# Softmax row sums by adding DMA, output halves in another order, and ScalarE makes the first copy of the running maximum

## The edit

The additions of the row sums leave GpSimd's arithmetic: SyncE copies the first chunk of probabilities of a unit into `sums`, and GpSimd issues two adding DMAs for each later chunk. GpSimd then folds the four rows of `sums` into one, a unit later. The row sums are turned at the fourth step of a unit, ahead of that step's maxima, and both output halves are made at the second step of the next unit; the query projection goes from the second step to the fourth. The first tile of each running maximum is copied from PSUM by ScalarE. The last unit's sums are turned by TensorE and don't go through DRAM. Buffers share room (`ones`, `bo`, the turned sums).

```diff
+    def outputs(u, c):
+
+        if u == U + 1 and c < 2:
+            return (c,)
+        return (0, 1) if c == 1 and 3 <= u <= U else ()
...
-        if c == 1 and u + 1 < U:
+        if c == 3 and u + 1 < U:
             job(("q", *divmod(u + 1, NB)))
         if s < 3:
             job(("k", 0, s + 1))
         if u % NB == NB - 1 and u < U - 1:
             job(("k", u // NB + 1, c))
-        if c == 3 and 2 <= u < U + 2:
-            job(("out", u - 2, 0))
-        if c == 0 and 3 <= u < U + 3:
-            job(("out", u - 3, 1))
+        for half in outputs(u, c):
+            job(("out", u - 3, half))
+        if (u, c) == (U + 1, 2):
+            job(("sum", U - 1))
+        if s >= LAST_OUT:
+            job(("out", U - 1, s - LAST_OUT))
...
+            def wait_sums(eng, u, c, half):
+                if c == 0:
+                    eng.wait_ge(sums_begun, 16 * (u + 1))
+                else:
+                    eng.wait_ge(sums_added[half], 16 * (u * (CH - 1) + c))
+
             def probabilities_read(eng, c):
                 eng.wait_ge(pv_done, (U - 2) * CH + c + 1)
-                eng.wait_ge(summed, ((U - 2) * CH + c + 1) * 2)
+                for half in range(2):
+                    wait_sums(eng, U - 2, c, half)
+
+            def sums_half(half):
+                return sums[:, 2 * half:2 * half + 2, :]
...
+                    def begin_sums(u):
+                        sp.wait_ge(exp_done, 2 * u * CH + 2)
+                        if u >= 1:
+                            sp.wait_ge(folded, 2 * u)
+                        sp.dma_start(sums[:], prob[u % 2][:, 0:KPC, :]).then_inc(sums_begun, 16)
+
                     def move_sums(u):
                         sp.wait_ge(row_sums, 4 * u + 2)
-                        if u >= 1:
-                            sp.wait_ge(token_sums_loaded, 16 * u)
                         to = sum_rows.rearrange("(a i) (g t) -> i a g t", a=4, g=4)
                         for g in range(4):
                             sp.dma_start(to[:, :, g, :], group_sums[bass.ts(g, 32), :].rearrange("i (a t) -> i a t", a=4)
-                                         ).then_inc(group_sums_stored, 16)
-                        sp.wait_ge(group_sums_stored, 64 * (u + 1))
+                                         ).then_inc(sums_moved, 16)
+                        sp.wait_ge(sums_moved, 80 * u + 64)
                         if u >= 1:
                             sp.wait_ge(row_sums, 4 * u)
-                        sp.dma_start(token_sums[:], sum_rows).then_inc(token_sums_loaded, 16)
+                        sp.dma_start(token_sums[:], sum_rows).then_inc(sums_moved, 16)
...
+                        u, c = divmod(s - SUB, CH)
+                        if c == 0 and 0 <= u < U - 1:
+                            begin_sums(u)
                         u, c = divmod(s, CH)
-                        if c == 2 and 2 <= u < U + 2:
+                        if c == 3 and 2 <= u < U + 1:
                             move_sums(u - 2)
...
+                    def turn_last_sums():
+                        key = ("sum", U - 1)
+                        claim(key)
+                        pe.wait_ge(folded, 2 * (U - 1) + 1)
+                        for t in range(TPB):
+                            last = nc.tensor.transpose(bank(key)[:, bass.ts(t, P)], acc[:, bass.ts(t, P)], ident[:])
+                        last.then_inc(w_ready, 1)
...
+                        if c == 3 and u + 1 < U:
+                            project(0, *divmod(u + 1, NB))
                         if u < U:
                             score(u, c)
                         if c == 0 and 1 <= u <= U:
                             turn_top(u - 1)
-                        if c == 1 and u + 1 < U:
-                            project(0, *divmod(u + 1, NB))
                         if s < 3:
                             project(1, 0, s + 1)
                         if u % NB == NB - 1 and u < U - 1:
                             project(1, u // NB + 1, c)
-                        if c == 3 and u == U:
-                            project_out(u - 2, 0)
-                        if c == 0 and u == U + 1:
-                            project_out(u - 3, 1)
+                        if u == U + 1:
+                            for half in outputs(u, c):
+                                project_out(u - 3, half)
                         if 0 <= pu < U:
                             weigh(pu, pc)
                         if c == 0 and 1 <= u <= U:
                             spread_top(u - 1)
-                        if c == 3 and 2 <= u < U + 2 and u != U:
-                            project_out(u - 2, 0)
-                        if c == 0 and 3 <= u < U + 3 and u != U + 1:
-                            project_out(u - 3, 1)
+                        if u <= U:
+                            for half in outputs(u, c):
+                                project_out(u - 3, half)
+                        if (u, c) == (U + 1, 2):
+                            turn_last_sums()
+                        if s >= LAST_OUT:
+                            project_out(U - 1, s - LAST_OUT)
...
                             act.wait_ge(pv_done, (u - 2) * CH + c + 1)
-                            act.wait_ge(summed, ((u - 2) * CH + c + 1) * 2)
+                        if u >= 2:
+                            wait_sums(act, u - 2, c, half)
                         act.wait_ge(scored, n + 1)
+                        if c == 0 and half == 0:
+                            if u >= 1:
+                                act.wait_ge(maxed, KT * u)
+                            if u >= 2:
+                                act.wait_ge(w_ready, jobs["turn", u - 2] + 1)
+                            if u >= 3:
+                                act.wait_ge(row_sums, 4 * (u - 3) + 2)
+                            nc.scalar.activation(top[:, u % 2, :], psum_s[:, 0, :], ACT.Copy).then_inc(maxed, 1)
                         nc.scalar.activation(pair(u, c, half), psum_s[:, 2 * half:2 * half + 2, :],
                                              ACT.Copy).then_inc(kept, 1)
...
-                            if c == 0 and t == 0:
-                                nc.vector.tensor_copy(top[:, u % 2, :], psum_s[:, t, :]).then_inc(maxed, 1)
-                            else:
+                            if c > 0 or t > 0:
...
+                        turned = top[:, (u + 1) % 2, :]
+                        dve.wait_ge(folded, 2 * (u + 1))
+                        nc.vector.transpose(turned, acc[:]).then_inc(row_sums, 1)
                         dve.wait_ge(row_sums, 4 * u + 1)
                         if u >= 1:
-                            dve.wait_ge(group_sums_stored, 64 * u)
+                            dve.wait_ge(sums_moved, 80 * (u - 1) + 64)
                         nc.vector.tensor_reduce(group_sums[:].rearrange("p (a t) -> p t a", a=4),
-                                                acc_turned[:].rearrange("p (t a r) -> p t a r", t=TPB, a=4), AX.X,
+                                                turned.rearrange("p (t a r) -> p t a r", t=TPB, a=4), AX.X,
                                                 ALU.add).then_inc(row_sums, 1)
 
                     def invert_sums(u):
-                        dve.wait_ge(token_sums_loaded, 16 * (u + 1))
+                        dve.wait_ge(sums_moved, 80 * (u + 1))
                         nc.vector.tensor_reduce(rsum[:, u % 2, :], token_sums[:].rearrange("p (g t) -> p t g", g=4), AX.X,
                                                 ALU.add).then_inc(row_sums, 1)
                         dve.wait_ge(row_sums, 4 * u + 3)
                         nc.vector.reciprocal(rsum[:, u % 2, :], rsum[:, u % 2, :]).then_inc(row_sums, 1)
 
+                    def invert_last_sums():
+                        key, u = ("sum", U - 1), U - 1
+                        dve.wait_ge(w_ready, jobs[key] + 1)
+                        nc.vector.tensor_reduce(rsum[:, u % 2, :], bank(key).rearrange("p (t k) -> p t k", t=TPB), AX.X,
+                                                ALU.add).then_inc(w_free, 1)
+                        dve.wait_ge(w_free, jobs[key] + 1)
+                        nc.vector.reciprocal(rsum[:, u % 2, :], rsum[:, u % 2, :]).then_inc(row_sums, 1)
+
...
+                        if c == 3 and 2 <= u < U + 1:
+                            sum_groups(u - 2)
                         if u < U:
                             largest(u, c, 0)
                         if c == 0 and 1 <= u <= U:
                             row_max(u - 1)
+                        if c == 3 and u + 1 < U:
+                            project_lo(0, *divmod(u + 1, NB))
                         if u < U:
                             largest(u, c, 1)
-                        if c == 1 and u + 1 < U:
-                            project_lo(0, *divmod(u + 1, NB))
                         if s < 3:
                             project_lo(1, 0, s + 1)
```

(114 more changed lines are left out.)

2 lines of the change are left out of this document (removed).

## The computation

```python
q = x @ (wq_codes * scales) + bq      # k and v likewise
scores = jnp.einsum('bqhd,bkhd->bhqk', q, k) / sqrt(128)
attn = jax.nn.softmax(scores, axis=-1)
out = jnp.einsum('bhqk,bkhd->bqhd', attn, v).reshape(B, S, 16 * 128)
return out @ (wo_codes * scales) + bo
```

## The kernel as it stood

| | us |
|---|---|
| time, median of 3 | 2693.77 (2691.39 to 2694.98) |
| the profiled execution | 2695.6, its span 2693.8 |
| TensorE busy | 2562.2 (95%) |
| VectorE busy | 2153.8 (80%) |
| GpSimd busy | 2180.4 (81%) |
| ScalarE busy | 1669.6 (62%) |

### Profiler output for the unedited kernel

One profiled execution on the slowest core, in us unless ns is written; L12 is line 12 of the kernel. 1 busy time (PEld: TensorE's weight loads), 2 busy tenths in 40 slices (PEclk: granted clock), 3 DMA queues, 4 the chain that ended last, 5 costly groups with the idle time before them and its releaser, 6 DMA issues. The chain is left out here.

```text
span 2693.8 us, 32626 instructions
## 1 busy us (share of the span) xinstructions
PE 2562.2 (95%) x10837; PEld 1849.5 (69%) x10837; DVE 2153.8 (80%) x3080; ACT 1669.6 (62%) x1914; POOL 2180.4 (81%) x1109
## 2 busy tenths in 40 slices
PE   7986999799999999999999999999999999996998
PEld 2333776677777777777777777776777777764877
DVE  5767676588888888888888888888888888887365
ACT  2234232477767777776777677767767777775165
POOL 2543899299989998998899899889989998997466
PEclk9998999999999999999999999999999999998999
DMA  2002565100000000000000000000000000003721
GB/s 72 0 0 67 162 175 172 34 13 5 9 19 3 13 5 17 5 10 5 17 13 1 21 5 9 5 17 5 9 21 1 13 5 9 1 5 68 250 71 56
DMA packets 122488, 93.73 MB, mean 35 GB/s; under 512 B 55423, under 2 KB 110962, under 8 KB 122067
## 3 DMA queue, kind: packets, MB, share of 16 engines
q1 hardware_dynamic: 119346, 84.43, 11.1%
q0 software_dynamic: 2976, 7.22, 0.8%
HBM read 64.95 MB, written 27.56 MB: 34 GB/s over the span
## 5 line engine op out<-in xcount | busy, mean ns | idle before, releaser
L1940 DVE TENSOR_TENSOR at_top<-at_psum_s,at_top 128x512 f32<-128x512 f32 x960 | 662.0, 690 | 190.1 <-ACT at_prob L1847 166.9
L1847 ACT ACTIVATE at_prob<-at_psum_s 128x1024 f32<-128x1024 f32 x512 | 521.4, 1018 | 347.4 <-PE at_psum_s L883 347.4
L2079 POOL TENSOR_TENSOR at_p_lo<-at_prob,at_p_hi 128x1024 fp32r<-128x1024 f32 x256 | 616.3, 2408 | 4.7 <-PE at_psum_o L883 3.5
L1853 ACT ACTIVATE at_prob<-at_prob 128x1024 f32<-128x1024 f32 x512 | 538.5, 1052 | 109.0 <-DVE at_prob L1929 107.7
L1929 DVE TENSOR_TENSOR at_prob<-at_prob,at_psum_m 128x1024 f32<-128x1024 f32 x512 | 604.0, 1211 | 0.0
L2108 POOL TENSOR_TENSOR at_acc<-at_acc,at_prob 128x1024 f32<-128x1024 f32 x189 | 453.3, 2398 | 82.7 <-ACT at_prob L1853 71.1
L1772 PE MATMUL at_psum_o<-at_prob,at_v 128*128 128x512 f32 x1024 | 483.1, 594 | 7.6 <-issue 3.7
L2112 POOL TENSOR_TENSOR at_acc<-at_acc,at_prob 128x1024 f32<-128x1024 f32 x189 | 454.8, 2406 | 0.0
L881 PE MATMUL at_psum_s<-at_q_hi,sw_gate_up_hi 128*128 128x512 f32 x1024 | 402.6, 393 | 5.4 <-DVE sw_gate_up_lo L1921 5.4
L882 PE MATMUL at_psum_s<-at_q_lo,sw_gate_up_hi 128*128 128x512 f32 x1024 | 401.5, 392 | 0.0
L883 PE MATMUL at_psum_s<-at_q_hi,sw_gate_up_lo 128*128 128x512 f32 x1024 | 400.3, 391 | 0.0
(11 more groups left out here) (348 smaller groups left out, 4602.9 us busy)
## 6 DMA issues: line engine op xcount, KB each, us to landing
ef_gate_up<-in_ef_gate_up SPq DMA_DIRECT2D x8, 1024.0 KB, 13.3
at_wq_split<-lf_pieces SPq DMA_DIRECT2D x8, 512.0 KB, 2.9
at_wk_split<-lf_pieces SPq DMA_DIRECT2D x8, 512.0 KB, 3.4
at_wv_split<-lf_pieces SPq DMA_DIRECT2D x8, 512.0 KB, 3.0
at_wo_split<-lf_pieces SPq DMA_DIRECT2D x8, 512.0 KB, 3.7
at_sum_rows<-at_group_sums SPq DMA_DIRECT2D x256, 2.0 KB, 1.5
ef_down<-in_ef_down SPq DMA_DIRECT2D x8, 512.0 KB, 12.6
ef_rows_in<-ef_zeros SPq DMA_DIRECT2D x23, 128.5 KB, 6.8
```

Source lines behind the costliest of these rows:

```text
L1847: nc.scalar.activation(pair(u, c, half), psum_s[:, 2 * half:2 * half + 2, :], ACT.Copy).then_inc(kept, 1)
L1853: nc.scalar.activation(part, part, ACT.Exp, scale=SCALE).then_inc(exp_done, 1)
L1940: nc.vector.tensor_tensor(top[:, u % 2, :], psum_s[:, t, :], top[:, u % 2, :], ALU.max).then_inc(maxed, 1)
L2079: nc.gpsimd.tensor_tensor(p_lo[:, at, :], part, p_hi[:, at, :].bitcast(F32), ALU.subtract).then_inc(p_lo_ready, 1)
```

## On the chip

New time over old: 1.0166, so slower.

The changed kernel takes 2738.56 us (2736.74 to 2740.59), the kernel before 2694.38: a ratio of 1.0166, 95% interval 1.0148 to 1.0183. It is 44 us slower; the forecast was 2682 us and faster.

What follows compares the result with a forecast made beforehand. The prediction took TensorE to bound the kernel. From 2693.8 us it took off 9 (first copy), 2 (end) and 1 (GpSimd), giving 2682 us, range 2660 to 2765.

Steps and rivals of the forecast that it cites:

- TensorE sets the pace, and the change takes no matmul out: In the attention TensorE is busy 198.71 of 200 us (900 to 1100 us); no matmul is removed.
- only waits that were there could change: From 600 to 2450 us the change can win only TensorE's waiting: 16.1 us in 18 waits for VectorE's row maximum.
- 1.4 us of row sums: In each unit, row sums that now precede the last maxima; counted against the gain of ScalarE's first copy.
- ScalarE's first copy wins 9 us: At a unit's start VectorE is ready 0.7 us earlier, 18 times: 12.6 of 16.1 us, 9 kept after costs.
- The adding copies fit, narrowly, if a pair takes 5 to 6 us: Row sums by DMA: the chain of copies and folding takes about 26 us, against about 29 us per unit.
- the way to 2880 us: Adding pair 7.5 us, chain 32 us: GpSimd's low parts late, 64 units lose 3 us each; slower overall given 0.30.
- Freeing GpSimd wins 1 us: GpSimd gives up row-sum additions, but TensorE waited only 1.2 us for it: 1 us won at most.
- the end 2 us: At the kernel's end the last sums skip DRAM (VectorE waited 1.60 us), with one reduction fewer: about 2 us won.

## Review

### Why the prediction was wrong

The main cause of the 44 us: all output additions of a unit (its two halves) now stand together in VectorE's queue in the second step, just ahead of the subtraction that makes the low part of the next output, for which TensorE waits. With one of the two halves moved one step earlier, together with its projection and the inversion of the sums, the changed kernel took 2712.42 us instead of 2738.56: 26 of the 44 us. Both halves in the second step, put into the kernel before without the rest of the change, made that one about 15 us slower (2709.06 us, ratio 1.0049, 1.0032 to 1.0066), though mostly by another wait, as told below.

- **TensorE sets the pace, and the change takes no matmul out.** Right. From 900 to 1100 us it started 858 matmuls where it had started 884, at the same granted clock; the loss shows as operands that come late.
- **The failed step: only waits that were there could change.** The prediction took the 16.1 us that TensorE waited before the spreading of the maximum as the whole field, and priced the new order by 1.4 us of row sums. It had no term for the two output halves together in the second step, nor for the query projection that left it. In the trace before, the low part of the output was ready 0.3 us ahead of the matmul that needs it (0.28 in median over the units); a wait of nothing was a slack of 0.3 us. The change put 2.1 us in front of it where 0.75 us had stood, and TensorE then waited 32.4 us for it in 40 places. The distances between scores and weighing, summed over the units, grew by 35 us (6.8 to 41.7).
- **TensorE's own second step counts too.** The output projections of both halves take TensorE 1.43 us and the query projection 1.39 us (medians of the traces). In the changed kernel the one came into the second step and the other left it, so TensorE arrives no later at the weighing, while VectorE starts the low part 3.1 us after its last maxima instead of 1.9. An estimate from these numbers, less a slack of 0.2 us, is 1 us at each of 40 places, some 38 us; 35 were measured. With the halves apart VectorE is as early as before the change (1.8 us), but TensorE arrives about 0.7 us sooner: the estimate is some 15 us, and the distance was 18 us above the kernel before. With both halves in the second step of the kernel before, where the query projection had stayed, VectorE was 1.9 us later and TensorE 1.4 us, and only 3.6 us came before the weighing; 15.3 us came between scores, whose PSUM banks wait for VectorE's maxima. So the query projection's leaving seems to be part of this wait. That is argued and not shown: the changed kernel with only that projection put back wasn't run.
- **It was VectorE's queue, and then the banks.** With the additions behind the low part the wait fell from 30.5 to 2.6 us (600 to 2450 us), but the time only to 2725.54 us, since TensorE now waited 24.3 us for the two PSUM banks of the projections, both full until VectorE has added. With both halves in the first step it was 2720.46 us. Taking them apart left the least, 2712.42 us, with 16.7 us of the first wait and none listed of the second.
- **ScalarE's first copy wins 9 us.** Right for the kernel before, wrong in the sum. Alone in that kernel, it gave 8.3 us (2686.26 us, ratio 0.9972, 0.9961 to 0.9983). In the changed kernel it was worth 3.8 us, not clear of the noise (2742.36 us without it): there the wait for the row maximum was gone with either engine's copy (3.0 us with VectorE's), because the output addition that used to close the fourth step had moved; in the kernel before the move of the two halves alone took the distances ahead of the spreading from 19.1 to 3.6 us. Two parts of the change aimed at the same wait, and it could be won once.
- **The adding copies fit, narrowly, if a pair takes 5 to 6 us.** The outcome was right, the size was not. One copy landed in 5.3 us in median, but a pair took 7.7, which is the 7.5 us of the way to 2880 us. The chain was not 32 us long for all that: each half goes on when its own copy has landed, so that neighbouring pairs overlap, and from the plain copy to the end of the folding it took 30.1 us in median. It filled the unit, without a pause in any of 62. GpSimd stood in its waits (259.6 us), but its low parts were in time until the last unit. With the additions back on GpSimd, in the same order, the kernel took 2735.61 us instead of 2738.56: the copies cost about 3 us, not clear of the noise.
- **The size of one adding copy.** The Trainium skill, page "Collectives: The Full Stack", in the section on the bandwidth ceiling, says that the add of a reduce-scatter needs two source reads and a copy one. The trace agrees in direction, 5.3 us beside 3.0 for a plain copy of 512 KB, less than double; that copy went to DRAM and from SyncE's queue, so more than the add differs. The Trainium skill, page "DMA: Bandwidth & Descriptors", section on the anatomy of one DMA, fits a copy by 2.0 us plus its bytes at 436 GB/s; by that a second read of 512 KB would add an estimated 1.2 us to 3.2, 4.4 in all. Here it was 5.3, which decides.
- **Freeing GpSimd wins 1 us, and the end 2 us.** The first is too small to be told. Behind the last weighing the kernel was 1.6 us shorter (240.2 us instead of 241.8), near the 2 us, but the kernels with this end scatter from 240.1 to 243.3. Ahead of it, it went the other way: GpSimd issues and folds in one queue, so in the last unit its low part stood behind a fold that waited 5.8 us for adding copies, and TensorE waited 5.7 us for that low part. From the last spread to the last weighing it took 29.2 us instead of 23.5, and 24.4 with GpSimd adding.

What stays open is the rest: with the halves apart the kernel is still 17 us over the one before. About 9 us of that lie in the run of units (1913.4 us instead of 1904.2) and 8.5 between the last spread and the last weighing (32.0 instead of 23.5). In the run of units 18 us more before the weighing and 9.8 us for the late low part of the query stand against the 19 us that the spreading gave back. Moving the query projection back was tried only where other waits had taken over: the kernel with late additions became 3.5 us slower, with 18.1 us of waiting for the two banks, and the one with both halves in the first step 14 us slower, with 37.0 us in which VectorE waited for sums from DRAM. Nor was GpSimd's adding tried in an order with less waiting; with both halves in the first step ScalarE waited 36.2 us for the adding copies, where it was 1.3 in the changed kernel.

### What to carry to other kernels

When an engine waits nowhere, read how long before its use each operand is ready, since that slack, 0.3 us here, is all that a reordering may spend. It is spent from both sides: by work put ahead of the operand in its maker's queue, and, as the estimate above suggests, by work taken out ahead of its use in the pacing engine's own. Work moved in the queue of an engine off the critical path needs a term of its own in the sum: list what then stands ahead of every operation that the pacing engine waits for, and which buffers stay full the longer. And when two parts of a change take away the same wait, count it once.

### What the runs showed of the hardware

An adding DMA of 512 KB from SBUF to SBUF landed in 5.3 us in median (4.8 the first of a pair, 6.6 the second), and took GpSimd's queue 0.95 us on average to issue. With such copies at a DMA share of 0.67 VectorE and ScalarE weren't slowed: VectorE's shift took 1211 ns before and after, ScalarE's copy 1018 and 1019. GpSimd's subtraction went from 2408 to 2458 ns, and was 2407 with GpSimd adding.
